# Normalising the input rows group by group, two chained norms folded into one, and loading inputs in the order of their use

### What is the reference?

```
h = layernorm(x)                      # no weight: (x - mean) * rsqrt(var + 1e-5)
h = h + mamba2(layernorm(h) * ln1_w + ln1_b)
h = h + mlp(layernorm(h) * ln2_w + ln2_b)
x = x + h
x = x + cross_attention(layernorm(x), context)
x = x + mixture_of_experts(layernorm(x))
```

### What was edited?

The statistics, the roots and the norms are now made per group of four tiles. With v the variance of a row of `X`, the first norm's factor is (v + e)^-1/2, and the product of both norms' factors is ((1 + e) v + e^2)^-1/2; both come from one logarithm and one exponential over a pair (`vpair`, `lpair`, `rpair`), with the shifts in `npair`. ScalarE writes both `nrm` and `HR` straight from `X` (`rows_normed`, `rows_kept`); VectorE keeps the statistics (`input_stats`, `input_moments`, `input_shift`). Group 0 is done ahead of the loop, the next groups between the scan steps of the group before.

The loads are issued as: `X` group 0, `consts`, `cols`, `in_proj`, `rows`, `X` group 1, `out_proj`, the small tables, `X` groups 2 and 3, and then the rest as before. Each user waits for what it uses. TensorE waits for the scaled `wout` only at the first `out_project`. The pad row, and with it the padding stores, is now released at the end of group 0 instead of ahead of the loop. The table for square roots is gone. The keys and values of the context stay where they were in the groups.

The diff, without the lists of semaphore names and with unchanged lines cut:

```diff
@@ -113,6 +113,7 @@
         std = sb("std", [P, NT])
         rstd = sb("rstd", [P, NT])
+        vpair, lpair, rpair, npair = (sb(n, [P, NG, 2, TG]) for n in ("vpair", "lpair", "rpair", "npair"))
         kb2 = sb("kb2", [P, KB, 2])
         hnb = sb("hnb", [P, TG])
...
@@ -284,16 +286,22 @@
         def _(sp):
             xv = t["x"].rearrange("b (t p) d -> p (b t) d", p=P)
-            for g in range(NG):
+
+            def load_rows(g):
                 sp.dma_start(X[:, g * TG:(g + 1) * TG, :], xv[:, g * TG:(g + 1) * TG, :]).then_inc(x_in[g], 16)
-            prm = [(consts[:, :, :], t["consts"].rearrange("c p n -> p c n")),
-                   (headmask[:, :], t["headmask"]), (iota12[:, :], t["iota12"]), (tokid[:, :], t["tokid"]),
-                   (colv[:, :], t["cols"]), (rowv[:, :], t["rows"].partition_broadcast(P)),
-                   (win, t["in_proj"].rearrange("(k p) e -> p k e", p=P)),
-                   (wout, t["out_proj"].rearrange("(k p) d -> p k d", p=P))]
-            for dst, src in prm:
-                sp.dma_start(dst, src).then_inc(prm_in, 16)
-            assert len(prm) == 8
+
+            load_rows(0)
+            sp.dma_start(consts[:, :, :], t["consts"].rearrange("c p n -> p c n")).then_inc(first_in, 16)
+            sp.dma_start(colv[:, :], t["cols"]).then_inc(first_in, 16)
+            sp.dma_start(win, t["in_proj"].rearrange("(k p) e -> p k e", p=P)).then_inc(first_in, 16)
+            sp.dma_start(rowv[:, :], t["rows"].partition_broadcast(P)).then_inc(row_in, 16)
+            load_rows(1)
+            sp.dma_start(wout, t["out_proj"].rearrange("(k p) d -> p k d", p=P)).then_inc(wout_in, 16)
+            sp.dma_start(headmask[:, :], t["headmask"]).then_inc(prm_in, 16)
+            sp.dma_start(iota12[:, :], t["iota12"]).then_inc(prm_in, 16)
+            sp.dma_start(tokid[:, :], t["tokid"]).then_inc(prm_in, 16)
+            load_rows(2)
+            load_rows(3)
             sp.dma_start(wfc, t["fc"].rearrange("(k p) f -> p k f", p=P)).then_inc(mlp_in, 16)
             sp.dma_start(wproj, t["proj"].rearrange("(k p) d -> p k d", p=P)).then_inc(mlp_in, 16)
...
@@ -404,7 +412,7 @@
             TT, TS, STT = dve.tensor_tensor, dve.tensor_scalar, dve.scalar_tensor_tensor
-            def moments(a, m, st=st, mean=mean, var=var):
+            def moments(a, m, st=st, mean=mean, var=var, eps=EPS):
                 s = slice(a, a + m)
...
@@ -413,7 +421,7 @@
                 c(TS(mean[:, s], la[:, s], 0.5, None, ALU.mult))
                 c(STT(var[:, s], lb[:, s], 0.25, lb[:, s], ALU.mult, ALU.mult))
-                c(TS(lc[:, s], lc[:, s], 1.0 / D, EPS, ALU.mult, ALU.add))
+                c(TS(lc[:, s], lc[:, s], 1.0 / D, eps, ALU.mult, ALU.add))
                 f()
                 return TT(var[:, s], lc[:, s], var[:, s], ALU.add)
...
@@ -422,45 +430,34 @@
             c(dve.memset(wg[:, :, E:], 0.0))
-            for i in range(NT):
-                if i % TG == 0:
-                    dve.wait_ge(x_in[i // TG], 16)
-                c(dve.bn_stats(st[:, i, :], X[:, i, :]))
-            f()
-            moments(0, NT).then_inc(S["ln_var"], 1)
-            dve.wait_ge(S["ln_std"], 1 + 1)
-            c(dve.reciprocal(rstd[:, :], std[:, :]))
-            restart()
-            for i in range(NT):
-                c(TS(HR[:, i, :], X[:, i, :], mean[:, i:i + 1], rstd[:, i:i + 1], ALU.subtract, ALU.mult))
-            f()
-            for i in range(NT):
-                c(dve.bn_stats(st[:, i, :], HR[:, i, :]))
-            f()
-            moments(0, NT).then_inc(S["ln_var"], 1)
-
-            dve.wait_ge(prm_in, 8 * 16)
-            c(dve.memset(padrow, 0.0))
-            f()
-            dve.tensor_copy(padrow[:, D:D + 1], tokid[:, NT:NT + 1]).then_inc(S["pad_ready"], 1)
-            TS(aneg[:, :], rowv[:, RO["alog"]:RO["alog"] + NH], 80.0, None, ALU.min).then_inc(S["aneg_in"], 1)
-            dve.wait_ge(S["ln_std"], 2 + 1)
-            c(dve.reciprocal(rstd[:, :], std[:, :]))
-            dve.wait_ge(S["aneg_exp"], 1 + 1)
-            c(TS(aneg[:, :], aneg[:, :], -1.0, None, ALU.mult))
-            restart()
-
+            def input_stats(g):
+                dve.wait_ge(x_in[g], 16)
+                for j in range(TG):
+                    c(dve.bn_stats(st[:, TG * g + j, :], X[:, TG * g + j, :]))
+
+            def input_moments(g):
+
+                f()
+                c(moments(TG * g, TG, eps=0.0))
+                f()
+                v = var[:, TG * g:TG * g + TG]
+                c(TS(vpair[:, g, 0, :], v, 1.0, EPS, ALU.mult, ALU.add))
+                TS(vpair[:, g, 1, :], v, 1.0 + EPS, EPS * EPS, ALU.mult, ALU.add).then_inc(S["ln_var"], 1)
+
+            def input_shift(g):
+                dve.wait_ge(S["ln_std"], g + 1 + 1)
+                dve.sem_inc(dve_pad, 1)
+                STT(npair[:, g, :, :], mean[:, TG * g:TG * g + TG].unsqueeze(1).to_broadcast([P, 2, TG]), -1.0, rpair[:, g, :, :],
+                    ALU.mult, ALU.mult).then_inc(S["ln_nb"], 1)
+
+            input_stats(0)
+            input_moments(0)
+            input_shift(0)
             sm = {k: v[:, :, :] for k, v in small.items()}
-            def row_norm(g, j):
-
-                i = TG * g + j
-                if j == 0:
-                    dve.wait_ge(S["nT_ps"], KB * g + 1)
-                ins = TS(nrm[:, j, :], HR[:, i, :], mean[:, i:i + 1], rstd[:, i:i + 1], ALU.subtract, ALU.mult)
-                c(ins) if j < TG - 1 else ins.then_inc(S["n_ready"], 1)
-
             def row_turned(g):
+                if g == 0:
+                    dve.wait_ge(first_in, 3 * 16)
                 for k in range(KB):
                     dve.wait_ge(S["nT_ps"], KB * g + k + 1 + 1)
...
@@ -478,9 +475,11 @@
             c(dve.memset(pre[:, :, 0:TAPS - 1], 0.0))
-            for j in range(TG):
-                row_norm(0, j)
             row_turned(0)
+            dve.wait_ge(row_in, 16)
+            TS(aneg[:, :], rowv[:, RO["alog"]:RO["alog"] + NH], 80.0, None, ALU.min).then_inc(S["aneg_in"], 1)
+            dve.wait_ge(S["aneg_exp"], 1 + 1)
+            c(TS(aneg[:, :], aneg[:, :], -1.0, None, ALU.mult))
             dt_raw(0)
             for g in range(NG):
...
@@ -590,9 +589,12 @@
                         before(j + 1)
                         if g + 1 < NG:
-                            row_norm(g + 1, j)
-                            if j == TG - 2:
-                                row_norm(g + 1, TG - 1)
+                            if j == 0:
+                                input_stats(g + 1)
+                            elif j == 1:
+                                input_moments(g + 1)
+                            else:
+                                input_shift(g + 1)
                         elif j == 0:
                             for jj in range(TG):
...
@@ -609,14 +611,19 @@
                     mlp_turned(0)
                 if g == 0:
+                    dve.wait_ge(prm_in, 3 * 16)
                     TT(kb2[:, :, :], colv[:, CO["bk"]:CO["bk"] + KB].unsqueeze(2).to_broadcast([P, KB, 2]),
                        headmask[:, 0:2].unsqueeze(1).to_broadcast([P, KB, 2]), ALU.mult).then_inc(S["kb_ready"], 1)
+                    c(dve.memset(padrow, 0.0))
+                    f()
+                    dve.tensor_copy(padrow[:, D:D + 1], tokid[:, NT:NT + 1]).then_inc(S["pad_ready"], 1)
                 dve.wait_ge(S["ss_ready"], TG * g + TG + 1)
...
                     dt_raw(g + 1)
                 dve.wait_ge(S["rms_std"], g + 1 + 1)
+                dve.wait_ge(S["hr_ready"], g + 1 + 1)
                 dve.sem_inc(dve_pad, 1)
                 for j in range(TG):
...
@@ -1055,15 +1062,36 @@
             SQRT, LOG_EXP, GELU, SILU = 3, 6, 10, 18
-            table(SQRT)
+            table(LOG_EXP)
             for name in act_names:
                 act.sem_inc(S[name], 1)
-            for r in range(2):
-                act.wait_ge(S["ln_var"], r + 1 + 1)
-                A(std[:, :], var[:, :], ACT.Sqrt).then_inc(S["ln_std"], 1)
-            table(LOG_EXP)
+
+            def input_roots(g):
+                act.wait_ge(S["ln_var"], g + 1 + 1)
+                act.sem_inc(act_pad, 1)
+                A(lpair[:, g, :, :], vpair[:, g, :, :], ACT.Ln).then_inc(S["ln_ln"], 1)
+                act.wait_ge(S["ln_ln"], g + 1 + 1)
+                act.sem_inc(act_pad, 1)
+                A(rpair[:, g, :, :], lpair[:, g, :, :], ACT.Exp, scale=-0.5).then_inc(S["ln_std"], 1)
+
+            def rows_normed(g):
+                act.wait_ge(S["ln_nb"], g + 1 + 1)
+                act.wait_ge(S["nT_ps"], KB * g + 1)
+                for j in range(TG):
+                    ins = A(nrm[:, j, :], X[:, TG * g + j, :], ACT.Identity, bias=npair[:, g, 1, j:j + 1], scale=rpair[:, g, 1, j:j + 1])
+                ins.then_inc(S["n_ready"], 1)
+
+            def rows_kept(g):
+                for j in range(TG):
```

(22 more changed lines are left out.)

### What did one profiled run look like?

The page is one execution under the profiler, slowest core; times in us unless marked ns, Lnnn a source line. Parts: engine busy times, 40 slices in busy tenths (PEclk is TensorE's granted clock), DMA queues, the critical chain, the costliest instruction groups (busy, mean ns, idle before and its releaser), DMA issues.

```text
span 1079.9 us, 18453 instructions
## 1 busy us (share of the span) xinstructions
PE 963.4 (89%) x5676; PEld 758.5 (70%) x5677; DVE 525.7 (49%) x1220; ACT 443.1 (41%) x925; POOL 344.1 (32%) x293
## 2 busy tenths in 40 slices
PE   0889989899999997988888899899999999999995
PEld 0445456565666665767666788788889898889994
DVE  7776787777753326677777745221211111111211
ACT  0433625336343322654554555334334343334332
POOL 1151451615340104443837453512121221212121
PEclk9999999999899999999999999999999999999998
DMA  9999910000000000000205224664454444444221
GB/s 330 301 274 276 277 45 1 1 0 1 1 1 0 0 1 1 1 21 11 71 1 167 87 86 123 177 185 118 117 122 112 121 118 120 113 122 118 35 40 25
DMA packets 82736, 100.48 MB, mean 93 GB/s; under 512 B 7040, under 2 KB 76160, under 8 KB 82688
## 3 DMA queue, kind: packets, MB, share of 16 engines
q1 hardware_dynamic: 72464, 86.04, 27.7%
q0 software_dynamic: 10224, 13.83, 7.3%
HBM read 53.92 MB, written 45.94 MB: 92 GB/s over the span
## 4 chain that ended last, share of the span: by engine, by line
PE 51%; DVE 17%; DMA 12%; issue 8%; POOL 5%; ACT 4%; DVEq 0%; POOLq 0%; SPq 0%; ACTq 0%
PE ps L1849 11%; PE ps L1838 10%; DMA out_x<-scr 9%; PE ps L1698 5%; DVE reg L496 4%; PE ps L1706 4%; PE ps L1802 2%; PE ps L1642 2%; PE ps L1661 2%; DVE scr L803 2%; DMA scr<-slots 2%; POOL slots L1452 2%; PE ps L1792 2%; PE ps L1636 1%; PE ps L1819 1%
## 5 line engine op out<-in xcount | busy, mean ns | idle before, releaser
L1325 ACT ACTIVATE reg<-ps,bup 128x128 f32<-128x128 f32 x440 | 161.2, 367 | 249.1 <-PE ps L1838 219.5
L1849 PE MATMUL ps<-r,reg 128*128 128x256 f32 x880 | 209.3, 381 | 2.7 <-DVE scr L852 2.4
L1838 PEld LDWEIGHTS ps<-scr,r 128*128 128x128 f32 x1760 | 205.0, 192 | 5.9 <-issue 3.1
L1838 PE MATMUL ps<-scr,r 128*128 128x128 f32 x1760 | 206.5, 275 | 1.5 <-issue 1.4
L1491 POOL DMA_INDIRECT out_x<-scr x55 | 86.3, 1568 | 324.3 <-DVE scr L852 221.7
L1849 PEld LDWEIGHTS ps<-r,reg 128*128 128x128 f32 x880 | 158.8, 191 | 21.5 <-DVE scr L852 4.5
L832 DVE COPY scr<-ps 128x256 f32<-128x256 f32 x56 | 23.8, 425 | 196.0 <-PE ps L1828 196.0
L1443 POOL TENSOR_TENSOR scr<-scr,smx 128x616 f32<-128x616 f32 x64 | 78.1, 1220 | 94.2 <-DVE smx L808 88.9
L1802 PE MATMUL ps<-reg,scr 128*128 128x128 f32 x640 | 84.2, 282 | 1.2 <-DVE scr L816 1.2
L1802 PEld LDWEIGHTS ps<-reg,scr 128*128 128x128 f32 x640 | 80.3, 198 | 3.9 <-issue 2.1
L849 DVE TENSOR_TENSOR scr<-ps,bdn 128x256 f32<-128x256 f32 x55 | 23.3, 424 | 114.9 <-POOLq L1496 74.2
(11 more groups left out here) (265 smaller groups left out, 1324.8 us busy)
## 6 DMA issues: line engine op xcount, KB each, us to landing
slots<-scr SPq DMA_DIRECT2D x12, 2421.0 KB, 26.9
r<-in_Wup SPq DMA_DIRECT2D x16, 1024.0 KB, 5.8
r<-in_Wdown SPq DMA_DIRECT2D x16, 1024.0 KB, 8.5
scr<-slots SPq DMA_DIRECT2D x56, 134.5 KB, 2.1
X<-in_x SPq DMA_DIRECT2D x4, 512.0 KB, 5.7
out_x<-X SPq DMA_DIRECT2D x4, 512.0 KB, 3.7
bdn<-in_bdown SPq DMA_DIRECT2D x16, 128.0 KB, 8.2
ctxR<-in_ctxR SPq DMA_DIRECT2D x1, 1280.0 KB, 9.4
```

The source lines that it names most:

```text
L1325: A(eT[:, m, :], bank(2 + m % 4, TW), ACT.Gelu, bias=bup[s][:, m:m + 1]).then_inc(S["d_gel"], 1)
L1838: ins = mm(bank(2 + m % 4, TW), wup[s][:, c, m * P:(m + 1) * P], xT[:, c, :], start=(c == 0), stop=(c == KB - 1))
L1849: ins = mm(ps[:, 6 + r, 0:D], eT[:, m, r * P:(r + 1) * P], wdn[s][:, m, :], start=(m == 0), stop=(m == HB - 1))
```

### How fast was the old version?

| What | Value |
| --- | --- |
| median of 3 executions | 1083.05 us (1083.02 to 1084.11) |
| the profiled execution's own time | 1081.7 us |
| its span in the trace | 1079.9 us |
| TensorE busy | 963.4 us, 89% of the span |
| VectorE busy | 525.7 us, 49% |
| ScalarE busy | 443.1 us, 41% |
| GpSimd busy | 344.1 us, 32% |
| mean granted clock of TensorE | 0.98 of full speed |
| `X` loads | 4 of 512 KB |
| `consts`, `cols`, `in_proj` loads | 256 KB, 25.5 KB, 1160 KB |
| `rows`, `out_proj` loads | 778.5 KB, 512 KB |
| padding of `slots` | 12 stores of 2421 KB |

### What did the forecast say?

The prediction took a serial start to bound the time: loads of X, then VectorE's work on all 16 tiles, before TensorE's first turn. 1083 - 18 (start) - 1.5 (loop) = 1063.5 us, range 1060 to 1067.5.

### What happened to the run time?

Change in run time: -1.5%.

| What | Before | After |
| --- | --- | --- |
| median, same comparison | 1083.58 us (4 runs, 1083.02 to 1085.91) | 1068.25 us (4 runs, 1065.43 to 1069.26) |
| ratio, 95% interval | | 0.985 (0.9826 to 0.9875) |
| the profiled execution's own time | 1081.7 us | 1065.43 us |
| its span | 1079.9 us | 1063.6 us |
| TensorE, VectorE, ScalarE, GpSimd busy | 963.4, 525.7, 443.1, 344.1 us | 960.6, 513.0, 458.0, 340.3 us |

The kernel is faster by 15.3 us between the medians, and by 16.3 us between the two profiled executions. The forecast was 19.5 us less, at 1063.5 us; the median stands 0.75 us above the range's upper end of 1067.5 us.

The account below looks back on a forecast made before the run.

Parts of the forecast that it names:

- the gain of the start: Ahead of the loop: TensorE's first turn would start at about 11.5 us instead of 29.6 us, 18 us gone.
- The first `X` load: At the kernel's start: group 0 of X was put at about 6 us.
- Moments and roots: Ahead of the first turn, after the four statistics of group 0: about 1.2 us.
- the shift and the waits: Ahead of the first turn, after moments and roots: about 0.8 us.
- The four norms on ScalarE: Last piece before the first turn: 0.38 us each, from a copy of the same size, 1.5 us together.
- The weights: At the start: TensorE's weights should land at about 10.2 us, from almost the same bytes as the four X loads.
- a net gain of 1.5 us in the loop: In the loop: VectorE's saved row norms, less its and ScalarE's new work, take 1.5 us off three groups together.
- VectorE's statistics and moments: In the loop: VectorE gains under 3 us of them per group and loses four row norms, 5.4 us.
- ScalarE's norms: In the loop: eight more norms, some 3 us per group, mostly hidden in ScalarE's idle time of over 4 us.
- The later padding stores: They move some 50 us later; nothing needs them until attention, so they cost zero.
- The feared way to the other side: Half clock in the first group plus ScalarE stalling projections in three groups, 11 us: 1086 us; slower by over 0.2%: 0.02.
- the half clock: TensorE, begun early, gets half its clock over the first group's roughly 20 us of work, giving back about 10 us.

### Why was the prediction right on the start and wrong on the loop?

**What made it faster.** TensorE's first turn (its transpose of the first normalised rows) moved from 29.61 us to 11.32 us, 18.3 us, because the norms of the first four tiles no longer wait for the other twelve, and because their other inputs come in time. That is the main cause, and the measured 15.3 us is what remained of it. How much of it comes from folding the two norms into one, no run separates. An estimate from the trace of the kernel before: its second pass of statistics and its pass that wrote normalised rows took 5.33 and 6.14 us for 16 tiles, so they would take 2.9 us for four.

The prediction put the gain of the start at 18 us, and the mechanism was right. That the number came out so close is partly luck: the terms it lists add up to 10.9 us and not to the 11.5 us that it took, and its errors had different signs:

- The first `X` load was put at 6 us. The four statistics began at about 5.6 us, and the profile shows no wait for the load: VectorE was still setting its semaphores until 5.3 us.
- Moments and roots were taken at 1.2 us, and took 1.8 us; the shift and the waits were taken at 0.8 us, and took 0.3 us.
- The four norms on ScalarE were taken at 0.38 us each from a copy of the same size, 1.5 us together, and took 0.59 us each, which overlap to 2.08 us together.
- The weights were expected at about 10.2 us, and landed at about 10.8 us (issued at 2.4 us, 8.4 us to landing). TensorE, at 11.32 us, followed the norms and not this load, but by only half a microsecond.

**Every part of the start is needed.** With the old order of loads put back in the changed kernel, TensorE waited for `in_proj` until 15.84 us and the launch took 1072.48 us. With the new order alone in the kernel before, the launch took 1088.46 us, slower than the 1084.14 us measured beside it, as the last rows of `X` came at 17.8 us and VectorE still wanted them all. With TensorE's wait for `wout`, the output weights that GpSimd scales, put back ahead of the first turn, that turn came at 16.91 us and the launch took 1076.87 us. The prediction did not name this wait, although the first turn would have run into it.

**The failed step: a net gain of 1.5 us in the loop.** The prediction took VectorE's statistics and moments at under 3 us per group of four tiles, for 5.4 us of row norms saved. In group 1 they took 1.4 us for the statistics, 5.5 us for the moments and 0.9 us for the shift, 7.8 us in all. In place of a gain there was a loss of 1.2 us: the changed kernel was 18.3 us ahead at the first projection and 17.1 us at the start of the MLP, 2.7 us off the forecast. From one to the other, two traces with the old loop took 264.6 and 265.8 us, and three with the changed loop 265.8, 268.1 and 269.2 us, so no pair of them shows a gain. The small operations wait behind GpSimd's: `mean`, on four elements, took 2.20 us and ended with GpSimd's operation, against 0.17 us where GpSimd was idle. With the moments of two groups moved to a place where GpSimd has no work, they took 1.1 us, and group 1 became 2.1 us shorter than in the changed kernel at the same granted clock of 0.97, 1.0 us shorter than in the kernel before. So in group 1 the gain was there to be had, and the chosen place lost it; for the other groups that is not shown. The sign stood in the trace of the kernel before: the old norms took 5.4 us for four in the loop and 1.32 us for four ahead of it, and the prediction saw that and did not carry it over to the new operations. The cause was the same. VectorE's timeline of the kernel before in group 1, and then GpSimd's:

```profile
140.49 1.02 DVE L460 TENSOR_SCALAR nrm<-HR,mean,rstd 128x256 f32<-128x256 f32 x1
...
149.33 3.29 DVE L460 TENSOR_SCALAR nrm<-HR,mean,rstd 128x256 f32<-128x256 f32 x2
```

```profile
140.32 1.04 POOL L1387 TENSOR_TENSOR scr<-scr,cexp 128x512 f32<-128x512 f32 x1 [2.69 <-DVE scr L542]
...
151.21 1.26 POOL L1393 TENSOR_TENSOR scr<-scr,rowv 128x512 f32<-128x512 f32 x1
```

These old norms ended 0.15 us after an operation of GpSimd: at 141.51 us behind 141.36 us, and at 152.62 us behind 152.47 us.

The Trainium skill, SBUF — State Buffer, section Who interferes with whom, states that a VectorE instruction with two SBUF inputs contends with a GpSimd instruction that reads SBUF, that `tensor_scalar` can do so too in a two-port mode, and that whichever is issued first keeps the shared ports for its whole instruction while the other is blocked. The trace agrees: `la` and `lc`, with two inputs, and `mean`, a `tensor_scalar`, waited 0.7 to 2 us, while the statistics, with one input, took 0.41 us each beside GpSimd and 0.40 us ahead of the loop.

**What was priced rightly.** ScalarE's norms were expected to hide. In group 1 TensorE's largest waits were for VectorE, 3.7 us, while its waits for ScalarE, 1.5 and 0.4 us, were the same as in the kernel before. The later padding stores were priced at zero: they ran beside all of group 1, where the DMA engines moved 285 GB/s, and the kernel with moved moments had its shorter group 1 beside them.

**The feared way to the other side** was a half clock over the first group's 20 us of work and ScalarE's norms on the path. TensorE's granted clock was 1.00 of full speed from 11.3 to 35.7 us, so the early start cost no clock there. The prediction priced the half clock at 10 us; 20 us of work at half the clock would take 20 us more.

**What stays open.** Behind the loop, in code that is unchanged, the two profiled executions part again: the changed kernel won 1.7 us from the start of the MLP to the first product of the experts, and lost 2.5 us from there to the end. The other traces speak against the change as the reason. From the first product of the experts to the end, the kernel before took 438.8 us, the changed kernel 441.3 us, and the changed kernel with the old order of loads 441.1 us; but the kernel before with only its loads reordered took 441.5 us, norms and loop unchanged. From the MLP to that product the kernel before took 340.5 us, the others 337.0 to 339.4 us. So it is the one profiled execution of the kernel before that stands apart, and nine runs of that kernel spread over 5.4 us; what set it apart, no run tested. In the experts of the changed kernel TensorE stood idle for 1.7 us of a stretch of 4 us and then ran partly at the lower of its two clock levels. The stretches of that kernel:

```profile
656.70:660.70 4.00, 2.26 (x9) 2.01 (x10) 1.84 (x5) 0.00 (x0) 3.09 (x4) 0.86 0.49 110
660.70:664.70 4.00, 4.00 (x26) 3.82 (x26) 1.01 (x4) 1.66 (x5) 1.96 (x2) 0.72 0.30 95
```

The columns are the stretch, its length, the busy time of TensorE, its weight loads, VectorE, ScalarE and GpSimd, the granted clock, the busy share of the DMA engines and GB/s. The kernel before had a clock of 1.00 at this point of the experts.

### What carries over to other kernels?

Where all the engines wait for a long prologue, ask what the first unit of work needs, and have the norms, the loads and the waits all serve that unit: here the first turn came 4.5 us later with the old order of the loads, 5.6 us later with the wait for `wout` put back, and 24.9 us later with the new order alone (36.18 against 11.32 us). Before VectorE work is put between other operations, look at what GpSimd does at that moment; where the trace shows such operations ending with GpSimd's, count small ones by the length of GpSimd's operations, and not by their own. An operation that is slow only in one place of the trace tells something of that place, and what is put there in its stead may be slow as well.

### What did the runs show of the hardware that had not been expected?

- A VectorE operation on 128 x 4 elements can take 2.20 us beside GpSimd, thirteen times its 0.17 us alone.
- Setting 48 semaphores, one about every 0.09 us, held VectorE until 5.3 us of the span, longer than the first 512 KB of `X` needed: issued at 0.8 us, they landed 3.5 us later.
- Kernels with the same loop code had granted clocks of 0.95 to 1.00 over a group, and the clock alone does not give a group's length. With the changed loop, group 1 took 67.5 us at 0.97 and 68.1 and 68.3 us at 0.95; group 3 took 65.7 us at 1.00 and at 0.95; and group 0 took 66.1, 67.7 and 68.1 us, all at 0.95. That is as much as the effects looked for, so a difference between two groups needs a second sign, such as the engine's idle time or the start of one instruction.
